# Row maxima read from PSUM over two banks and one bank in turn, in place of one bank each

### What is the reference?

```python
q = _fq_sym(q, axis=-1)
k = _fq_sym(k, axis=-1)
v = _fq_sym(v, axis=2)
attn = jnp.einsum('bhqd,bhkd->bhqk', q, k)
attn = jax.nn.softmax(attn.astype(jnp.float32), axis=-1)
attn = _fq_unsigned(attn, axis=-1)      # steps of max/255
out = jnp.einsum('bhqk,bhkd->bhqd', attn, v)
```

### What was edited?

One VectorE operation now reads banks 4 and 5 together (a view of 2 × 482 columns, reduced over both axes) and one reads bank 6 (480 columns): 32 operations per item. The matmuls stay 48 in the same slots. The matmuls into banks 4 and 5 both wait for the last two-bank maximum, the one into bank 6 for the last one-bank maximum, and the two-bank maximum waits for the second of its two matmuls.

```diff
-        DA, A_AXIS = NA, AX.X
+        DA, A_AXIS = NA // 3 * 2, AX.XY
 
         def a_read(d):
 
-            return d + 1, bank(4 + d % 3)[:, 0:A_WIDE[d % 3]]
+            if d % 2 == 0:
+                return d // 2 * 3 + 2, bank(4, 2).rearrange("q (b n) -> q b n", b=2)[:, :, 0:A_WIDE[0]]
+            return d // 2 * 3 + 3, bank(6)[:, 0:A_WIDE[2]].unsqueeze(1)
 
         def a_free(item, i):
 
-            return item * DA + (i - 2)
+            return item * DA + (i // 3 * 2 + (0 if i % 3 == 2 else -1))
 
         def d_position(d):
 
-            return a_position(d)
+            return a_position(d // 2 * 3 + (1 if d % 2 == 0 else 2))
```

### What does the profiler show before the change?

One profiled execution on the slowest core, in us unless ns is written; L12 is line 12 of the kernel. 1 busy time (PEld: TensorE's weight loads), 2 busy tenths in 40 slices (PEclk: granted clock), 3 DMA queues, 4 the chain that ended last, 5 costly groups with the idle time before them and its releaser, 6 DMA issues.

```text
span 7248.6 us, 213057 instructions
## 1 busy us (share of the span) xinstructions
PE 6603.5 (91%) x61013; PEld 3635.5 (50%) x61013; DVE 6335.7 (87%) x12133; ACT 5992.7 (83%) x10619; POOL 5379.6 (74%) x5955
## 2 busy tenths in 40 slices
PE   4888699999999999999999999999999999993999
PEld 2444255555555555555545555555455545552776
DVE  3888799999999999999999999999999999993111
ACT  1444499999999999999999999999999999992222
POOL 0444399989998999899989998899898989990000
PEclk9999799999999999999999999999999999995999
DMA  2555565676557655755565567555655665552000
GB/s 72 164 168 161 135 117 117 117 132 116 116 116 130 119 118 114 132 115 116 116 130 117 117 114 133 118 116 114 130 117 119 111 135 116 116 111 65 3 3 3
DMA packets 2584782, 811.64 MB, mean 112 GB/s; under 512 B 2441206, under 2 KB 2560550, under 8 KB 2584390
## 3 DMA queue, kind: packets, MB, share of 16 engines
q1 hardware_dynamic: 2584518, 808.44, 54.5%
HBM read 125.66 MB, written 79.54 MB: 28 GB/s over the span
## 4 chain that ended last, share of the span: by engine, by line
ACT 34%; PE 22%; issue 18%; DVE 9%; ACTq 2%; SPq 1%; DMA 1%; POOL 1%; DVEq 0%; POOLq 0%
ACT R L928 33%; DVE MX L1122 8%; PE PS L709 6%; PE PS L699 6%; PE PS L805 4%; PE PS L821 3%; PE PS L718 2%; ACT OA L910 1%; ACTq L927 1%; SPq L438 1%; PE PS L813 1%; POOL RB L553 0%; DMA VS<-v_values 0%; ACTq L910 0%; PE PS L784 0%
## 5 line engine op out<-in xcount | busy, mean ns | idle before, releaser
L1122 DVE TENSOR_REDUCE MX<-PS 128x1 f32<-128x482 f32 (+1 forms) x9653 | 5549.8, 650 | 124.0 <-PE PS L699 123.6
L928 ACT ACTIVATE R<-PS,BS 128x1024 uint8<-128x1024 f32 (+1 forms) x4600 | 5394.3, 1200 | 156.1 <-PE PS L709 150.6
L553 POOL TENSOR_SCALAR RB<-X 128x1024 bf16<-128x1024 uint8 x4600 | 4741.7, 1045 | 631.6 <-PE PS L718 380.5
L699 PE MATMUL PS<-arena,QP 128*128 128x482 bf16 (+1 forms) x9653 | 3509.7, 371 | 120.1 <-DVE MX L1122 97.9
L709 PE MATMUL PS<-arena,QP 128*128 128x512 bf16 x9200 | 2736.9, 379 | 26.1 <-ACT R L928 17.7
L718 PEld LDWEIGHTS PS<-VB,RB 128*128 128x128 bf16 x36800 | 1579.6, 96 | 1052.3 <-ACT OA L910 240.8
L718 PE MATMUL PS<-VB,RB 128*128 128x32 bf16 x36800 | 1635.6, 177 | 198.0 <-ACT OA L910 162.1
L699 PEld LDWEIGHTS PS<-arena,QP 128*128 (+1 forms) x9653 | 915.5, 96 | 1038.4 <-DVE MX L1122 647.5
L709 PEld LDWEIGHTS PS<-arena,QP 128*128 (+1 forms) x9200 | 664.7, 97 | 787.4 <-ACT R L928 553.2
L928 ACT ACTIVATION_READ_ACCUMULATOR R<-PS,BS 128x1 f32 x4600 | 996.9, 217 | 0.0
L1238 DVE SCALAR_TENSOR_TENSOR VS<-PS,VS 128x176 f32<-128x176 f32 x234 | 93.8, 401 | 417.4 <-ACT VS L956 417.4
(11 more groups left out here) (115 smaller groups left out, 2131.6 us busy)
## 6 DMA issues: line engine op xcount, KB each, us to landing
k_parts<-arena SPq DMA_DIRECT2D x45, 1024.0 KB, 6.4
X<-R SPq DMA_TRANSPOSE x2300, 3.1
VS<-v_values SPq DMA_DIRECT2D x45, 576.0 KB, 6.0
arena<-k_parts SPq DMA_DIRECT2D x44, 526.0 KB, 3.9
arena<-k_parts SPq DMA_DIRECT2D x40, 578.5 KB, 4.0
arena<-in_ctx SPq DMA_DIRECT2D x45, 512.0 KB, 7.0
v_values<-arena SPq DMA_DIRECT2D x45, 512.0 KB, 3.3
QP<-q_parts SPq DMA_DIRECT2D x9, 800.0 KB, 5.3
```

Source lines behind the costliest of these rows:

```text
L553: pool.tensor_scalar(RB[h][:, :].rearrange("w (b j q) -> w b j q", b=4, j=2), TT[s][:, at:at + CH // 2].bitcast(U8).rearrange("w (b q j) - ...
L699: nc.tensor.matmul(bank(4 + i % 3)[:, 0:n], QP[:, bass.ds(qb, P)], KT[:, side * NK + at:side * NK + at + n], start=True, stop=True).then_i ...
L928: nc.scalar.activation(R[k % RING][:, at:at + w], bank(2 * slot, 2)[:, 0:w], ACT.Exp, bias=BS[:, u, 0:1], scale=BS[:, u, 1:2], accum_out=Z ...
L1122: nc.vector.tensor_reduce(MX[:, par * DA + d:par * DA + d + 1], ap, axis=A_AXIS, op=ALU.max).then_inc(a_used, 1)
```

### How long did it take before?

| | |
|---|---|
| median of 3 runs | 7241.54 us |
| the profiled execution | 7250.61 us, span 7248.6 us |
| TensorE matmul | 6603.5 us, 91% |
| VectorE | 6335.7 us, 87% |
| ScalarE | 5992.7 us, 83% |
| GpSimd | 5379.6 us, 74% |
| the maxima, 9653 operations | 5549.8 us, 650 ns each |
| the exponentials, 4600 operations | 5394.3 us, 1200 ns each |

### Did it help?

Change in run time: +15.8%.

The changed kernel takes 8387.88 us (median of 4 runs, 8386.64 to 8389.02) against 7240.33 us before on the same chip: 1.158 times as long, 95% interval 1.157 to 1.160, or 1,148 us more. It is slower, as forecast, and within the range, though only 38 us above its lower end, and the loss is 350 us less than the 1,500 us of the sum.

A forecast was written before the change was run, and what follows sets the result against it. It took VectorE to bound the kernel, ScalarE right behind. Per item 16 × 1.72 + 7.75 = 35.3 us, plus 0.3, made 35.6 against 28.1; times 200 items, +1,500 us: 8,740 us, range 8,350 to 9,020.

The forecast's parts named there:

- the sum: Whole kernel: 35.6 us per item against 28.1, times 200 items, makes +1,500 us.
- the ring: VectorE and TensorE on banks 4 and 5: read, refills and wake-ups run in series, 16 × 1.72 + 7.75 = 35.3 us per item.
- What VectorE saves: VectorE maxima: 16 of 48 operations per item go, and its own work falls by 0.07 us per triplet of banks.
- What bounded the kernel before: Stage of the change: VectorE bounds, ScalarE right behind, busy 282.7 and 281.1 of 287 us.
- the ring's fixed part: Each triplet of banks: read 1.15, wake-up 0.05, weight load 0.10, second matmul 0.37, wake-up 0.05, together 1.72 us.
- The gaps: TensorE between the two matmuls' starts: 0.41 us over values (7 per item), 0.64 over scores (7), 0.20 adjacent (2).
- the 0.3 us per item: Added to the 35.3 us per item for the turnover of bank 7 and VectorE's small operations.
- The base: Kernel before, stage of the change: 28.1 us per item, from 490 maxima in 287 us.

### Why the direction and the mechanism were right, and the size too large

**The cause.** Merging two VectorE reads (row maxima) of one bank each into one read of two banks makes both banks come free at the same moment, the end of the read, and makes the next read wait until both are full. Between the two matmuls that fill them TensorE's fixed order has other work. So read, first matmul, other work, second matmul and next read follow one another, where before one bank was refilled while another was read. That closed chain of waits is called the ring here. With exactly these waits put on the 48 one-bank maxima of before, and no merged operation, the kernel took 8625.67 us, more than the 8387.88 us of the change. With either wait alone it took 7377.92 and 7340.25 us, near the 7,244 us of before; with the merged operation kept and only its two matmuls put next to each other, 7532.67 us. So the waits cost the time, and the work between the two matmuls, 0.22 or 0.44 us in 14 of an item's 16 rings beyond the first matmul's own 0.20, most of it: 855 of 1,148 us. The rest is the ring itself: with the matmuls adjacent it takes 1.84 us, where three banks took 1.76 us before (28.15 us per item over 16).

**Why the merged read keeps both waits.** In this kernel each read raises its semaphore once, at its end, and so the merged read hands back both banks together. The Trainium skill, "PSUM — Partial Sum Buffer", section "PSUM bank collisions raise a hardware error", asks that semaphores guard PSUM by bank and quadrant (or, more simply, by bank) and not by address, since the hardware does not arbitrate between two engines in one of them. No run here tried a matmul into bank 4 before the read over it had ended.

**What VectorE saves was sized well.** The forecast had 1.15 us for the merged read from start to end, and 0.07 us less VectorE work for each triplet of banks (three pieces of the scores). The merged read lasts 1.162 us in the mean, a one-bank one of 480 columns 0.647 us, and two one-bank reads and a third take 1.79 us against 1.73 for a merged one and a third: 0.06 us less. The Trainium skill, "VectorE: DVE Perf Modes", section "The TRN2 errata — SBUF-src ops pay a fixed extra latency per instruction", has a cycle table with 120 + columns at 0.96 GHz for a PSUM source; an estimate from it is 1.13 us for 964 columns and 0.63 us for 482, and the trace agrees within 4%.

**What bounded the kernel before.** The forecast put VectorE first and ScalarE right behind. In mid-kernel both were busy 98% of the time, but the chain of work that ended last ran 33% through the exponentials of ScalarE and 8% through the maxima. ScalarE was at least as much the limit. The sum does not hang on it, since the ring is longer than what either needs.

**The step that was mis-sized: the ring's fixed part.** The forecast had 1.72 us in every ring beside the gap between the matmuls' starts (1.15 read, 0.05 wake-up, 0.10 weight load, 0.37 second matmul, 0.05 wake-up; a wake-up is the time from the end of one engine's operation to the start of the other's that waits for it). It measured 1.22 + 0.40 = 1.62 us. From a long read's start to the first matmul's start are 1.22 us, not 1.30: the record of the matmul starts together with that of its weight load, 0.06 us after the read ends (both at 3001.46), so the weight load should not have been added. The matmul's 0.36 us to its end and 0.04 us to the read are 0.40 in place of 0.42. 0.10 us in 16 rings of 200 items are 320 us, most of what the forecast had too much.

**The gaps were right.** The forecast took 0.41 and 0.64 us from matmul start to matmul start, seven of each per item, out of the kernel before; after the change the timeline shows 0.42 and 0.64, and long reads seven times about 2.04 and seven times 2.27 us apart. The two rings with adjacent matmuls took 1.92 and 2.01 us, not 1.82: one has a wake-up of 0.14 us, the other waits for ScalarE to empty bank 7. Those two add 0.29 us, and so use up the 0.3 us per item that the forecast had put beside the sum for bank 7 and VectorE's small operations.

**The base was a typical item, not a mean one.** The forecast counted +7.5 us from 28.1 us per item, read in an undisturbed stretch. Over the whole attention the operations that close an item stand 28.48 us apart on average before, and 34.12 us after: 5.64 × 200 = 1,128 us, near the measured 1,148. The forecast was 35.6 − 28.1 = 7.5, or 1.86 us more per item. Of these, 1.48 are the item after the change, the ring's fixed part above all, and 0.38 this base.

### To carry to other kernels

Before merging two operations over buffers that are handed back and forth, draw the ring: the longest read, the wake-up, the first refill, all that the producer's fixed order has between the refills, the last refill, the wake-up. If that sum is above the present pace, the merge loses; here 16 operations fewer per item saved about 1 us of work, and the item still became 5.6 us longer. If the merge is wanted, put the refills next to each other: that took back 855 of the 1,148 us here, though at 1.040 times the time of before it was still a loss. Compare rings per buffer group rather than busy shares.

### What did the runs show that was not expected?

- Fewer items stood out as long. Before the change eight of 200 items took over 2 us more than the median (31.6 to 38.5 us against 28.15); after it three did (37.6 to 40.1 against 34.06). With the change's waits on one-bank maxima it was three too, with adjacent matmuls seven, with either wait alone eight and seven. That the idle time of the other engines in the long ring took in the rest is likely and was not tested.
- In the very first item, before any exponential runs, nothing lies between the two matmuls, and yet the ring takes 2.24 us, as the timeline of TensorE and VectorE shows. The three matmuls of a PE row are two of banks 4 and 5 and one of bank 6. The windows view (busy us of TensorE, its weight loads, VectorE, ScalarE, GpSimd; then the granted clock) has a granted clock of 0.50 there, that is 1.2 GHz, and no work by ScalarE or GpSimd:

```profile
795.09 1.73 DVE L1124 TENSOR_REDUCE MX<-PS 128x1 f32<-128x964 f32 x2 [0.52 <-PE PS L701]
...
796.31 1.39 PE L701 MATMUL PS<-arena,QP 128*128 128x482 bf16 x3 [0.86 <-DVE MX L1124]
...
797.34 1.73 DVE L1124 TENSOR_REDUCE MX<-PS 128x1 f32<-128x964 f32 x2 [0.52 <-PE PS L701]
```

```profile
791.00:826.00 35.00, 21.32 (x47) 3.67 (x47) 27.22 (x33) 0.00 (x0) 0.00 (x0) 0.50 0.00 0
```

- The same 48 matmuls were at the same 0.50 before the change, and there the row of 48 maxima is 27.26 us long, 0.57 us each, the pace of mid-kernel: the slow clock cost nothing while a bank was refilled beside two others. In the ring both matmuls lie on the path: from the first matmul's start to the next long read are 1.03 us (796.31 to 797.34), where it is 0.62 with adjacent matmuls at granted clock 1.00, and the ring of 1.84 us becomes 2.24. The row of before:

```profile
791.23 27.26 DVE L1122 TENSOR_REDUCE MX<-PS 128x1 f32<-128x482 f32 x48 [0.38 <-DVE VB L1110]
```
